# The gated cross-attention block with a routed expert layer: pieces of each step in another order on every engine, router, ranks and lists in the PSUM bank of the transposes

## The chip, the cores and the metric

The kernel runs on one core of one Trainium2 chip. The metric is the device time of one execution in microseconds. TensorE is called PE here, VectorE DVE, ScalarE ACT, GpSimd POOL and SyncE SP, as in the profile.

## The reference, cut to what matters

There are 32 sequences of 128 tokens with 128 features, and a context of 77 rows of 96 features for each. A first block adds `tanh(g_xattn[0])` times a cross-attention block, a second adds `tanh(g_ffn[0])` times a layer of eight experts:

```python
x = x + tanh(g_xattn[0]) * xattn(layernorm(x), ctx, ...)
x = x + tanh(g_ffn[0]) * experts(layernorm(x), router_w, w1, b1, w2, b2)
```

The cross-attention block takes the best 32 of 77 scores for every token and head, averages the four heads, makes scales and shifts from the result (FiLM) before and after a long convolution, and ends in

```python
xt = x_text + y
h = layernorm(xt, g_ffn, b_ffn)
xt = xt + gelu(h @ W1 + b1) @ W2 + b2          # 128 -> 512 -> 128
return layernorm(xt, g_norm_out, b_norm_out)
```

The expert layer normalises once more, computes eight logits per token, takes the two best experts, and sums their outputs with weights from the softmax of the logits:

```python
logits = x_flat @ router_w.T
top_w, top_idx = top_k(softmax(logits), 2)
h = relu(x_flat @ w1[e].T + b1[e])             # 128 -> 512, per expert
y = h @ w2[e].T + b2[e]                        # 512 -> 128
```

## The kernel before, in words

The first half (up to about 324 us) computes attention, FiLM and the convolution. The change doesn't touch it. The second half, which this document is about, works on N = 8 blocks of four sequences (512 token rows) each, and then on tiles of 128 rows that all go to one expert.

**A block's pieces** (the functions with names in `_b`). `xt_add_b` and `xt_stats_b` (DVE) build `xt` and its statistics. `norm_factors` (POOL, lines 691 to 697) raises the variances to the power -0.5 and multiplies, two small instructions; it serves all three norms. `n1_b` (ACT) normalises, `tr1_b` (PE) transposes into PSUM bank 0, `tr1ev_b` (ACT) evicts. `up_b` (PE) and `gelu_b` (ACT) make the 512 hidden features in four parts, `down_b` (PE) sums them into PSUM bank 3 in two halves of the block. `xt2_add_b` and `xt2_stats_b` (DVE), `n2_b` (ACT), `x1_add_b` and `x1_stats_b` (DVE) finish the first block's output and start the third norm. `n3_b` and `high_b` (ACT), `low_b` (DVE) write the normalised rows as a pair of half-precision parts into a row buffer. `tr3_b` (PE, bank 0), `tr3ev_b` (ACT), `route_b` (PE) and `logit_b` (DVE) make the logits, and `choose_b` (DVE, lines 852 to 879) picks the two experts and counts them.

**Ranks and lists.** `rank_b` (PE) counts, with matrices of ones, how many rows before each row went to the same expert. `slots_b` (DVE, lines 897 to 906) turns that into a place in the buffer XS in HBM. `scatter_b` (POOL, line 914) sends a block's rows there with eight indirect DMAs, `rows(0, ..)` to `rows(7)` in `pool_step`. After each block from the second on, `count_pe`, `list_dve` (lines 994 to 1042), `list_pe` and `list_ev_dve` write a list of the next tiles: which expert and which place in XS. Router, ranks, counts and lists use bank 3, the bank of `down_b`.

**A tile's pieces** (names in `_c`). SP loads 128 rows of XS (`load_c`). `turn_c` (PE, line 1077) transposes them, `turn_ev_c` (ACT) evicts, `dest_c` (DVE) works out the destination. `up_c` (PE, lines 1099 to 1106), `high_c` (ACT, 1126) and `low_c` (DVE, 1130) make the hidden features as two half-precision parts, `down_c` (PE, 1116 to 1119) multiplies back, `yev_c` (DVE, 1138) evicts into a ring of four buffers and `scatter_c` (POOL, 1144) sends the result to YP in HBM by indirect DMA. `yev_c` of tile j waits until the scatter of tile j - 4 has landed.

**The order.** It is written out by hand. There are eleven steps, i = 0 to 10, and every engine runs its own program of a step (`pe_step`, `act_step`, `dve_step`, `pool_step`, lines 1216 to 1356). Step i works on block i up to its second norm, block i - 1 up to its third, block i - 2 up to the choice of experts, and block i - 3 in ranks, slots, scatter and list. Steps 5 to 10 also work on the eight tiles of group i - 4, which may use the rows of blocks 0 to i - 4. The last 23 tiles run after step 10. Each engine takes its instructions in the order written and waits on semaphores in between.

**What lets a group start.** SP (lines 1498 to 1504) waits until all eight rows of every block up to g have landed and until the list of group g is there, before it loads the first tile of group g:

```python
for s in range(XW_RING):
    sp.wait_ge(sent_of[s], 16 * 2 * GROUP * len(range(s, g + 1, XW_RING)))
sp.wait_ge(st3.list_ready, 3 * g)
for j in range(first, end):
    ...
    load_c(sp, j, places[j % 4])
```

The rows of block g are scattered in step g + 3, and group g is worked on in step g + 4. In between, `x1_stats_b` of block i - 1 (DVE) signals `s3`, for which POOL's `norm_factors(.., mv3, rs3, ..)` waits.

Of the kernel before, what the change touches and what calls it, by code (L numbers as in the profile page):

```python
# [83 lines left out]
def build(nc, t, out):  # L84
    with ExitStack() as ctx:
# [748 lines left out]
        def route_b(eng, i):  # L834
            wait(eng, st2.tr3ev, i, 1, 1)
            wait(eng, st2.logit, i, 1, 0)
            wait(eng, st2.gate_prod, i, 1, 0)
            eng.wait_ge(st2.xt2, min(i + 3, N))
            if i - 1 in LISTS:
                eng.wait_ge(st3.list_ready, 3 * (i - 1))  # L840
            for j in range(GROUP):
                last = nc.tensor.matmul(PS[:, 3, j * E:(j + 1) * E], x3T[:, j * T:(j + 1) * T], RW[:, :], start=True,
                                        stop=True)
            last.then_inc(st2.route, 1)

# [35 lines left out]
        def rank_b(eng, i):  # L881
            wait(eng, st2.gate_hot, i, 2, 2)
            wait(eng, st2.gate_sum, i, 2, 0)
            wait(eng, st2.gate_prod, i, 1, 0)
            of = picked.rearrange("p (j e) -> p j e", e=E)
            o = PS[:, 3, 64:64 + GROUP * E]
# [3 lines left out]
            for j in range(GROUP - 1):  # L890
                left_b = GROUP - 1 - j
                last = nc.tensor.matmul(PS[:, 3, 64 + (j + 1) * E:64 + GROUP * E], ones16[:, :],
                                        of[:, j:j + 1, :].to_broadcast([128, left_b, E]), start=False,
                                        stop=j == GROUP - 2, skip_group_check=True)
            last.then_inc(st2.rank, 1)

        def slots_b(eng, i):
            wait(eng, st2.rank, i, 1, 1)
            nc.vector.tensor_tensor(product.rearrange("p (k n) -> p k n", k=2), onehot,
                                    PS[:, 3, 64:64 + GROUP * E].unsqueeze(1).to_broadcast([128, 2, GROUP * E]),  # L900
# [87 lines left out]
        def count_pe(eng, g):  # L988
            eng.wait_ge(st2.gate_sum, 2 * (g + 1))
            eng.wait_ge(st2.logit, g + 1)  # L990
            nc.tensor.matmul(PS[:, 3, 128:128 + E], ones16[:, :], so_far[:, (g + 1) % 2, :], start=True, stop=True,
                             skip_group_check=True).then_inc(st3.count, 1)

        def list_dve(eng, g):
# [10 lines left out]
            counts = PS[:, 3, 128:128 + E]  # L1005
# [40 lines left out]
        def list_pe(eng, g):  # L1046
            first, end = LISTS[g]
            eng.wait_ge(st3.list_diag, 2 * g)
            nc.tensor.matmul(PS[:, 3, 256:256 + 2 * (end - first)], ones16[:, :], diag[:, 0:2 * (end - first)], start=True,
                             stop=True, skip_group_check=True).then_inc(st3.list_bcast, 1)  # L1050

        def list_ev_dve(eng, g):
# [3 lines left out]
            nc.vector.tensor_scalar(list_i[0:1, LIST + first:LIST + end], PS[0:1, 3, 256 + m:256 + 2 * m], float(TS), None,  # L1056
                                    ALU.mult).then_inc(st3.list_ready, 1)
            nc.vector.tensor_scalar(list_i[0:1, first:end], PS[0:1, 3, 256:256 + m], float(E - 1), None,
                                    ALU.min).then_inc(st3.list_ready, 1)
            nc.vector.tensor_copy(expert_of[:, first:end], PS[:, 3, 256:256 + m]).then_inc(st3.list_ready, 1)  # L1060
# [155 lines left out]
        def pe_step(eng, i, expert):  # L1216
# [21 lines left out]
            if i < N:  # L1238
                down_b(eng, i, (0, 1))
            tile(3)  # L1240
            if i < N:
                down_b(eng, i, (2, 3))
            if i + 1 < N:
                tr1_b(eng, i + 1)
# [9 lines left out]
        def act_step(eng, i):  # L1254
# [10 lines left out]
            if i < N:  # L1265
                gelu_b(eng, i, (2, 3))
            tile(0)
            if i + 1 < N:
                n1_b(eng, i + 1)
            tile(1)  # L1270
            if 1 <= i <= N:
                n2_b(eng, i - 1)
            tile(2)
            if 2 <= i < N + 2:
                n3_b(eng, i - 2)
            tile(3)
            if i + 1 < N:
                tr1ev_b(eng, i + 1)
            tile(4)
            if 2 <= i < N + 2:  # L1280
                high_b(eng, i - 2)
# [5 lines left out]
        def dve_step(eng, i):  # L1287
# [13 lines left out]
            if i + 2 < N:  # L1301
                xt_add_b(eng, i + 2)
            tile(1)
            if i - 3 in LISTS:
                list_ev_dve(eng, i - 3)
            if i + 2 < N:
                xt_stats_b(eng, i + 2)
            tile(2)
            if 1 <= i <= N:
                x1_add_b(eng, i - 1)  # L1310
            tile(3)
            if 1 <= i <= N:
                x1_stats_b(eng, i - 1)
            if i < N:
                xt2_add_b(eng, i)
# [12 lines left out]
        def pool_step(eng, i):  # L1328
# [287 lines left out]
        def _(act):  # L1616
# [65 lines left out]
            tr1ev_b(act, 0)  # L1682
            for i in range(STEPS):
# [245 lines left out]
```

## Time and profile before

| | us |
|---|---|
| three executions: median, lowest, highest | 688.43, 687.58, 690.77 |
| profiled execution: its own time | 689.71 |
| its span | 687.9 |
| PE, DVE busy | 462.8 (67%), 488.6 (71%) |
| ACT, POOL busy | 278.7 (41%), 346.2 (50%) |
| mean granted TensorE clock | 0.792 of full |

Times in the rows count from the start of the span. An engine's busy time leaves out semaphore waits and the gap after a DMA that it issues, so 50% on POOL is less than the time in which its queue is taken. A row of the timeline gives the start, the duration, the engine, the line, the tiles and, in brackets, how long the engine stood idle before it and what it waited for. An arrow reads "out <- in".

### The profile page before, as it was taken

The numbers are of one execution on the slowest core, as the hardware profiler recorded it, in microseconds if no ns is written. First come the engines' busy times: TensorE is split into PE (matmuls) and PEld (weight loads), VectorE is DVE, ScalarE is ACT, GpSimd is POOL, SyncE is SP. The second block draws the span as 40 slices with busy tenths as digits, with TensorE's granted clock in tenths as the row PEclk, the third lists the DMA queues.
The fourth block names the chain that finished last, engine by engine and source line by source line (L and its number), as shares of the span: only waits on it lengthen the run. The fifth ranks groups of instructions, "written<-read, shape, count | busy, mean of one in ns | idle before, by whom it ended". The sixth has DMA issues, their size and how long they took to land.

```text
span 687.9 us, 14472 instructions
## 1 busy us (share of the span) xinstructions
PE 462.8 (67%) x3710; PEld 336.9 (49%) x3710; DVE 488.6 (71%) x2923; ACT 278.7 (41%) x658; POOL 346.2 (50%) x438
## 2 busy tenths in 40 slices
PE   0526275577956877778576766959795767879940
PEld 0424245264553633558354442838484655757730
DVE  7948999999999999512478684756575747535538
ACT  5705264351644533321466552627261534334410
POOL 6997358374473730353322564564555656624420
PEclk9857597875878659775689876989897978989985
DMA  4000053725610000001600002020202122222137
GB/s 132 22 2 14 1 98 67 145 53 91 115 29 7 0 1 0 0 5 32 241 1 0 21 32 55 22 75 24 70 29 67 41 67 71 83 71 56 47 124 264
DMA packets 58742, 39.13 MB, mean 57 GB/s; under 512 B 40185, under 2 KB 52537, under 8 KB 58425
## 3 DMA queue, kind: packets, MB, share of 16 engines
q1 hardware_dynamic: 52912, 28.27, 16.9%
q0 software_dynamic: 4320, 8.92, 3.9%
q10 hardware_dynamic: 1448, 1.19, 0.7%
q8 instruction: 31, 0.51, 0.3%
q14 instruction: 31, 0.25, 0.1%
HBM read 26.22 MB, written 12.14 MB: 56 GB/s over the span
## 4 chain that ended last, share of the span: by engine, by line
DVE 33%; PE 28%; issue 12%; POOL 12%; DMA 8%; ACT 4%; SPq 2%; DVEq 0%; POOLq 0%; ACTq 0%
DVE top L388 8%; DVE Y L392 6%; DVE left_odd L392 5%; PE PS L745 5%; PE PS L767 3%; PE PS L1116 3%; POOL TOEP L1544 3%; DVE X L1153 2%; DMA XS<-XIN 2%; POOL YP L1144 2%; DVE Y L408 2%; PE PS L1099 2%; PE PS L1104 2%; DMA TOEP<-XS 2%; PE PS L1106 2%
## 5 line engine op out<-in xcount | busy, mean ns | idle before, releaser
L1144 POOL DMA_INDIRECT YP<-TOEP x71 | 69.2, 974 | 92.0 <-DVE TOEP L1091 57.5
L1130 DVE SCALAR_TENSOR_TENSOR TOEP<-PS,TOEP 128x512 f16<-128x512 f32 x71 | 49.1, 691 | 80.5 <-ACT TOEP L1126 80.5
L445 PE MATMUL PS<-ident,Y 128*77 128x128 f32 x256 | 45.7, 361 | 51.3 <-POOL Y L434 51.3
L914 POOL DMA_INDIRECT XS<-XIN x64 | 62.7, 979 | 24.8 <-issue 17.7
L445 PEld LDWEIGHTS PS<-ident,Y 128*77 128x77 f32 x256 | 44.2, 212 | 53.4 <-issue 48.4
L1126 ACT ACTIVATE TOEP<-PS 128x512 f16<-128x512 f32 x71 | 42.3, 596 | 54.5 <-PE PS L1106 53.4
L1106 PE MATMUL PS<-TOEP 128*128 128x128 f16 x284 | 61.8, 235 | 0.0
L1104 PE MATMUL PS<-TOEP 128*128 128x128 f16 x284 | 61.4, 235 | 0.0
L1105 PE MATMUL PS<-TOEP 128*128 128x128 f16 x284 | 60.6, 231 | 0.0
L1116 PE MATMUL PS<-TOEP 128*128 x284 | 56.2, 278 | 5.7 <-DVE TOEP L1138 4.6
L392 DVE MATCH_REPLACE8 Y<-top,Y 128x77 f32<-128x77 f32 x256 | 53.9, 220 | 0.0
L695 POOL TENSOR_TENSOR rs<-mv,mhalf 128x4 f32<-128x4 f32 x24 | 26.4, 1099 | 53.3 <-DVE mv L687 36.8
L388 DVE MAX8 top<-Y 128x8 f32<-128x77 f32 x320 | 52.0, 222 | 0.0
L1117 PE MATMUL PS<-TOEP 128*128 x284 | 51.8, 222 | 0.0
L1085 ACT ACTIVATE TOEP<-PS 128x256 f16<-128x256 f16 x71 | 27.0, 381 | 58.9 <-PE PS L1077 58.9
L745 PE MATMUL PS<-xlT,W1g 128*128 128x512 f32 x64 | 46.3, 873 | 6.5 <-ACT TOEP L752 4.4
L417 ACT ACTIVATE Y<-Y,neg_max 128x77 f32<-128x77 f32 x128 | 35.2, 348 | 32.0 <-DVE neg_max L395 32.0
L477 PE MATMUL PS<-WF,CT 128*128 128x512 f32 x64 | 45.6, 802 | 0.0
L286 ACT ACTIVATE xl<-X,rs 128x128 f32 (+1 forms) x32 | 13.2, 481 | 78.1 <-POOL rs L272 46.0
L1077 PE MATMUL PS<-ident,TOEP 128*128 128x128 f16 x142 | 21.7, 240 | 30.1 <-DMA TOEP<-XS 28.4
L752 ACT ACTIVATE TOEP<-PS,b1p 128x512 f32<-128x512 f32 x32 | 21.8, 687 | 48.8 <-PE PS L745 48.5
L392 DVE MATCH_REPLACE8 left_odd<-top,left_odd 128x77 f32<-128x77 f32 x192 | 40.5, 220 | 0.0
(279 smaller groups left out, 1393.3 us busy)
## 6 DMA issues: line engine op xcount, KB each, us to landing
TOEP<-kpad SPq DMA_DIRECT2D x8, 1024.0 KB, 9.3
TOEP<-XS SPq DMA_DIRECT2D x71, 65.0 KB, 1.9
TOEP<-in_E SPq DMA_DIRECT2D x2, 2048.0 KB, 11.2
FO<-YP SPq DMA_DIRECT2D x8, 512.0 KB, 6.6
X<-in_x SPq DMA_DIRECT2D x8, 256.0 KB, 6.5
out<-X SPq DMA_DIRECT2D x8, 256.0 KB, 3.4
YP<-TOEP POOLq DMA_INDIRECT x71, 2.3
XS<-XIN POOLq DMA_INDIRECT x64, 2.4
```

The source lines that it names most:

```text
L388: nc.vector.max(top[:, r, j, :], src).then_inc(st.max_done, 1)
L392: nc.vector.match_replace(l[:, j, :], top[:, r, j, :], src, PICKED).then_inc(repl_done, 1)
L445: last = nc.tensor.matmul(PS[0:G, 3, j * T:(j + 1) * T], A[:, h, j, :], ident[:, :], start=h == 0, stop=h == H - 1)
L745: nc.tensor.matmul(PS[:, 1 + c % 2, :], W1g[:, c * 128:(c + 1) * 128], hT[:, :], start=True, stop=True).then_inc(st2.up, 1)
L914: nc.gpsimd.indirect_dma_start(out=XS.ap(), out_offset=bass.IndirectOffsetOnAxis(ap=slots[:, s, n:n + 1], axis=0), in_=xrow[:, s, n % GROU ...
L1104: nc.tensor.matmul(o, w[0], x[0], start=False, stop=False, skip_group_check=True)
L1105: nc.tensor.matmul(o, w[0], x[1], start=False, stop=False, skip_group_check=True)
L1106: last = nc.tensor.matmul(o, w[1], x[0], start=False, stop=c == CH - 1, skip_group_check=True)
L1116: nc.tensor.matmul(o, h[0], E2s[:, bass.ds(e, 1), c, :], start=c == 0, stop=False, skip_group_check=True)
L1117: nc.tensor.matmul(o[:, D:], h[1], E2s[:, bass.ds(e, 1), c, 0:D], start=False, stop=c == CH - 1, skip_group_check=True)
L1130: nc.vector.scalar_tensor_tensor(out=hids_flat[:, j % HS_RING, 1, :], in0=PS[:, 4 + j % 2, :], scalar=0.0, in1=hids_flat[:, j % HS_RING, 0 ...
L1144: nc.gpsimd.indirect_dma_start(out=YP.ap(), out_offset=bass.IndirectOffsetOnAxis(ap=dest[:, j:j + 1], axis=0), in_=ys[:, j % YS_RING, :], ...
```

## The change

It puts the pieces of each step in another order on PE, ACT, DVE and POOL, and moves router, ranks, counts and lists from PSUM bank 3 to bank 0, with the waits that belong to it.

- **PE**: the transposes for the next block stand right after the ups; the first half of `down_b` after tile 0, counts and ranks after tile 1 (at the head only in the last step), the second half of `down_b` behind them; `list_pe` after tile 3.
- **ACT**: the eviction of the next block's transposes stands right after the gelus; `n2_b` after tile 0, `n3_b` after tile 1, `high_b` after tile 2, and `n1_b`, now two blocks ahead, after tile 3.
- **DVE**: `xt_add_b` stands first; slots and list after tile 1 and `x1_add_b` (at the head only in the last step); `x1_stats_b` after tile 2; the list's eviction and the second norm's adds and statistics after tile 3; `low_b` after tile 4.
- **POOL**: the first norm's factors, tile 0, the third norm's factors, tile 1, rows 0 to 3, tile 2, rows 4 and 5, tile 3, the second norm's factors, rows 6 and 7, then tiles 4 to 7. In the last step rows 0 to 5 stand first.

```diff
 def tr1_b:
-            wait(eng, st2.tr3ev, i, 1, -3)
+            wait(eng, st2.logit, i, 1, -3)
 def down_b:
-                wait(eng, st2.logit, i, 1, -2)
-                wait(eng, st2.gate_prod, i, 1, -2)
-                if i - 3 in LISTS:
-                    eng.wait_ge(st3.list_ready, 3 * (i - 3))
 def tr3_b:
+            wait(eng, st2.gate_prod, i, 1, 0)
+            if i - 1 in LISTS:
+                eng.wait_ge(st3.list_ready, 3 * (i - 1))
 def route_b:
-            wait(eng, st2.gate_prod, i, 1, 0)
-            eng.wait_ge(st2.xt2, min(i + 3, N))
-            if i - 1 in LISTS:
-                eng.wait_ge(st3.list_ready, 3 * (i - 1))
 def rank_b:
+            eng.wait_ge(st2.tr1ev, min(i + 5, N))
 def count_pe:
+            eng.wait_ge(st2.tr1ev, min(g + 5, N))
 def pe_step:
-            if i - 3 in LISTS:
-                count_pe(eng, i - 3)
-            if i >= 3:
-                rank_b(eng, i - 3)
+            if i == STEPS - 1:
+                ranks()
             if i < N:
                 up_b(eng, i, (0, 1))
             if g is not None:
                 begin_pe(eng, g, expert)
             if i < N:
                 up_b(eng, i, (2, 3))
+            if i + 1 < N:
+                tr1_b(eng, i + 1)
             tile(0)
+            if i < N:
+                down_b(eng, i, (0, 1))
             tile(1)
+            if i < STEPS - 1:
+                ranks()
+            if i < N:
+                down_b(eng, i, (2, 3))
+            tile(2)
+            tile(3)
             if i - 3 in LISTS:
                 list_pe(eng, i - 3)
...
 def dve_step:
-            if i >= 3:
-                slots_b(eng, i - 3)
-            if i - 3 in LISTS:
-                list_dve(eng, i - 3)
+            if i == STEPS - 1:
+                places()
+            if i + 2 < N:
+                xt_add_b(eng, i + 2)
             if g is not None:
                 begin_dve(eng, g)
             tile(0)
             if i + 2 < N:
+                xt_stats_b(eng, i + 2)
             tile(1)
+            if 1 <= i <= N:
+                x1_add_b(eng, i - 1)
+            if i < STEPS - 1:
+                places()
+            tile(2)
+            if 1 <= i <= N:
+                x1_stats_b(eng, i - 1)
+            tile(3)
+            if i < N:
+                xt2_add_b(eng, i)
...
 def pool_step:
-            rows(0, 1, 2)
-            tile(0)
+            if i == STEPS - 1:
+                rows(0, 1, 2, 3, 4, 5)
             if i + 2 < N:
                 norm_factors(eng, i + 2, mv1, rs1, st2.s1, st2.r1, st2.n1)
-            tile(1)
-            rows(3, 4)
-            tile(2)
+            tile(0)
             if 1 <= i <= N:
                 norm_factors(eng, i - 1, mv3, rs3, st2.s3, st2.r3, st2.n3)
+            tile(1)
+            if i < STEPS - 1:
+                rows(0, 1, 2, 3)
+            tile(2)
+            if i < STEPS - 1:
+                rows(4, 5)
             tile(3)
-            rows(5, 6)
-            tile(4)
             if i < N:
                 norm_factors(eng, i, mv2, rs2, st2.s2, st2.r2, st2.n2)
+            rows(6, 7)
+            tile(4)
             tile(5)
-            rows(7)
             tile(6)
             tile(7)
```

`ranks()` is `count_pe` and `rank_b` of block i - 3, `places()` is `slots_b` and `list_dve` of block i - 3. Before the loop ACT now also does `n1_b` of block 1.

## Rows read from the trace of the kernel before

**Rows 1.** Waits between 457 and 490.5 us: us in total, times, longest
```profile
PE PS L1077 <- DMA TOEP<-XS: 4.9, 2, 4.3
```

**Rows 2.** Timeline of PE, first transposes of a group of tiles
```profile
422.14 0.28 PE L1077 MATMUL PS<-ident,TOEP 128*128 128x128 f16 x2 [2.27 <-DMA TOEP<-XS]
...
458.98 0.39 PE L1077 MATMUL PS<-ident,TOEP 128*128 128x128 f16 x2 [4.33 <-DMA TOEP<-XS]
...
492.08 0.28 PE L1077 MATMUL PS<-ident,TOEP 128*128 128x128 f16 x2 [1.43 <-DMA TOEP<-XS]
...
525.31 0.39 PE L1077 MATMUL PS<-ident,TOEP 128*128 128x128 f16 x2 [5.19 <-DMA TOEP<-XS]
...
554.76 0.39 PE L1077 MATMUL PS<-ident,TOEP 128*128 128x128 f16 x2 [5.87 <-DMA TOEP<-XS]
...
579.86 0.39 PE L1077 MATMUL PS<-ident,TOEP 128*128 128x128 f16 x2 [2.23 <-DMA TOEP<-XS]
...
605.92 0.40 PE L1077 MATMUL PS<-ident,TOEP 128*128 128x128 f16 x2 [4.47 <-DMA TOEP<-XS]
```

**Rows 3.** Timeline of POOL, the last row of a block (steps 4, 6, 8, 9, 10)
```profile
417.07 1.03 POOL L914 DMA_INDIRECT XS<-XIN  x1 [0.55 <-DVE XIN L905]
...
487.37 0.96 POOL L914 DMA_INDIRECT XS<-XIN  x1 [0.30 <-issue]
...
549.39 0.96 POOL L914 DMA_INDIRECT XS<-XIN  x1 [0.30 <-issue]
...
575.18 0.96 POOL L914 DMA_INDIRECT XS<-XIN  x1 [0.30 <-issue]
...
601.03 0.96 POOL L914 DMA_INDIRECT XS<-XIN  x1 [0.30 <-issue]
```

**Rows 4.** Timeline of POOL in step 6, around two pairs of factors
```profile
477.47 1.04 POOL L695 TENSOR_TENSOR rs<-mv,mhalf 128x4 f32<-128x4 f32 x1 [2.53 <-DVE mv L687]
...
479.33 1.04 POOL L1144 DMA_INDIRECT YP<-TOEP  x1 [0.54 <-issue]
...
483.19 0.96 POOL L1144 DMA_INDIRECT YP<-TOEP  x1 [0.30 <-issue]
...
486.03 1.03 POOL L1144 DMA_INDIRECT YP<-TOEP  x1 [0.54 <-DVE XIN L863]
```

**Rows 5.** Timeline of DVE: evictions of tile 1 (steps 5 to 9), 475.64 of tile 3
```profile
435.08 0.41 DVE L1138 TENSOR_REDUCE TOEP<-PS 128x128 f32<-128x256 f32 x1
...
469.52 0.42 DVE L1138 TENSOR_REDUCE TOEP<-PS 128x128 f32<-128x256 f32 x1
...
475.64 0.41 DVE L1138 TENSOR_REDUCE TOEP<-PS 128x128 f32<-128x256 f32 x1
...
502.33 0.41 DVE L1138 TENSOR_REDUCE TOEP<-PS 128x128 f32<-128x256 f32 x1
...
534.41 0.42 DVE L1138 TENSOR_REDUCE TOEP<-PS 128x128 f32<-128x256 f32 x1
...
563.13 0.42 DVE L1138 TENSOR_REDUCE TOEP<-PS 128x128 f32<-128x256 f32 x1
```

**Rows 6.** Timeline of DVE: third norm's adds and statistics; slots and list
```profile
472.13 0.68 DVE L792 TENSOR_TENSOR xl<-xl,row_params 128x512 f32<-128x512 f32 x1
...
475.97 0.86 DVE L681 BATCH_NORM_STATS2 stats<-X 128x6 f32<-128x128 f32 x4
...
477.22 0.17 DVE L687 TENSOR_SCALAR mv<-mv 128x4 f32<-128x4 f32 x1
...
487.46 0.22 DVE L899 TENSOR_TENSOR XIN<-XIN,PS 128x64 f32<-128x64 f16 x1
...
491.06 0.17 DVE L1040 SCALAR_TENSOR_TENSOR XIN<-XIN 128x8 f32<-128x8 f32 x1
```

**Rows 7.** Timeline of PE: one half of a block's down
```profile
471.32 2.05 PE L767 MATMUL PS<-W,TOEP 128*128 128x128 f32 x16
```

**Rows 8.** Timeline of ACT: the high part of E1
```profile
345.53 3.61 ACT L1160 ACTIVATE TOEP<-TOEP 128x4096 f16<-128x4096 f32 x1
```

More of the change, by code:

```diff
@@ L836, in route_b @@
             wait(eng, st2.logit, i, 1, 0)
-            wait(eng, st2.gate_prod, i, 1, 0)
-            eng.wait_ge(st2.xt2, min(i + 3, N))
-            if i - 1 in LISTS:
-                eng.wait_ge(st3.list_ready, 3 * (i - 1))
             for j in range(GROUP):
-                last = nc.tensor.matmul(PS[:, 3, j * E:(j + 1) * E], x3T[:, j * T:(j + 1) * T], RW[:, :], start=True,
+                last = nc.tensor.matmul(PS[:, 0, j * E:(j + 1) * E], x3T[:, j * T:(j + 1) * T], RW[:, :], start=True,
                                         stop=True)
@@ L891, in rank_b @@
                 left_b = GROUP - 1 - j
-                last = nc.tensor.matmul(PS[:, 3, 64 + (j + 1) * E:64 + GROUP * E], ones16[:, :],
+                last = nc.tensor.matmul(PS[:, 0, 64 + (j + 1) * E:64 + GROUP * E], ones16[:, :],
                                         of[:, j:j + 1, :].to_broadcast([128, left_b, E]), start=False,
@@ L990, in count_pe @@
             eng.wait_ge(st2.logit, g + 1)
-            nc.tensor.matmul(PS[:, 3, 128:128 + E], ones16[:, :], so_far[:, (g + 1) % 2, :], start=True, stop=True,
+            eng.wait_ge(st2.tr1ev, min(g + 5, N))
+            nc.tensor.matmul(PS[:, 0, 128:128 + E], ones16[:, :], so_far[:, (g + 1) % 2, :], start=True, stop=True,
                              skip_group_check=True).then_inc(st3.count, 1)
@@ L1003, in link @@
                 eng.wait_ge(st3.list_chain, n)
-            counts = PS[:, 3, 128:128 + E]
+            counts = PS[:, 0, 128:128 + E]
             eng.wait_ge(st3.count, g)
@@ L1048, in list_pe @@
             eng.wait_ge(st3.list_diag, 2 * g)
-            nc.tensor.matmul(PS[:, 3, 256:256 + 2 * (end - first)], ones16[:, :], diag[:, 0:2 * (end - first)], start=True,
+            nc.tensor.matmul(PS[:, 0, 256:256 + 2 * (end - first)], ones16[:, :], diag[:, 0:2 * (end - first)], start=True,
                              stop=True, skip_group_check=True).then_inc(st3.list_bcast, 1)
@@ L1055, in list_ev_dve @@
             eng.wait_ge(st3.list_bcast, g)
-            nc.vector.tensor_scalar(list_i[0:1, LIST + first:LIST + end], PS[0:1, 3, 256 + m:256 + 2 * m], float(TS), None,
+            nc.vector.tensor_scalar(list_i[0:1, LIST + first:LIST + end], PS[0:1, 0, 256 + m:256 + 2 * m], float(TS), None,
                                     ALU.mult).then_inc(st3.list_ready, 1)
-            nc.vector.tensor_scalar(list_i[0:1, first:end], PS[0:1, 3, 256:256 + m], float(E - 1), None,
+            nc.vector.tensor_scalar(list_i[0:1, first:end], PS[0:1, 0, 256:256 + m], float(E - 1), None,
                                     ALU.min).then_inc(st3.list_ready, 1)
-            nc.vector.tensor_copy(expert_of[:, first:end], PS[:, 3, 256:256 + m]).then_inc(st3.list_ready, 1)
+            nc.vector.tensor_copy(expert_of[:, first:end], PS[:, 0, 256:256 + m]).then_inc(st3.list_ready, 1)
         def ring(eng, sems, j, size):
@@ L1221, in tile, with ranks @@
                     tile_pe(eng, g, n, expert)
-            if i - 3 in LISTS:
-                count_pe(eng, i - 3)
-            if i >= 3:
-                rank_b(eng, i - 3)
+            def ranks():
+                if i - 3 in LISTS:
+                    count_pe(eng, i - 3)
+                if i >= 3:
+                    rank_b(eng, i - 3)
+            if i == STEPS - 1:
+                ranks()
             if i < N:
@@ L1266, in act_step @@
                 gelu_b(eng, i, (2, 3))
+            if i + 1 < N:
+                tr1ev_b(eng, i + 1)
             tile(0)
-            if i + 1 < N:
-                n1_b(eng, i + 1)
-            tile(1)
             if 1 <= i <= N:
                 n2_b(eng, i - 1)
+            tile(1)
+            if 2 <= i < N + 2:
+                n3_b(eng, i - 2)
             tile(2)
             if 2 <= i < N + 2:
-                n3_b(eng, i - 2)
+                high_b(eng, i - 2)
             tile(3)
-            if i + 1 < N:
-                tr1ev_b(eng, i + 1)
+            if i + 2 < N:
+                n1_b(eng, i + 2)
             tile(4)
             if 2 <= i < N + 2:
-                high_b(eng, i - 2)
                 tr3ev_b(eng, i - 2)
@@ L1301, in dve_step @@
             if i + 2 < N:
-                xt_add_b(eng, i + 2)
+                xt_stats_b(eng, i + 2)
             tile(1)
+            if 1 <= i <= N:
[8 more added lines that the diff above has]
+                xt2_add_b(eng, i)
             if i - 3 in LISTS:
                 list_ev_dve(eng, i - 3)
[L1306 to L1315, printed above, removed]
-            tile(4)
             if i < N:
                 xt2_stats_b(eng, i)
-            tile(5)
+            tile(4)
             if 2 <= i < N + 2:
                 low_b(eng, i - 2)
+            tile(5)
             tile(6)
@@ L1682, in _ @@
             tr1ev_b(act, 0)
+            n1_b(act, 1)
             for i in range(STEPS):
```

24 lines of the change are left out of this document (11 added, 13 removed).

## The prediction

> **What bounds the kernel now.** I read the page first, then the waits of each stage, then the timelines of PE, POOL and DVE over one step. The page shows no engine full: PE 67%, DVE 71%, POOL 50%. The waits of a tiled step say where the end is decided: PE stands 4.3 us in one piece at the head of the step until the first rows of the next group of experts' tiles come back from HBM [rows 1]. Call B(i) the start of that first transpose of step i (i = 5 to 10, and F for the closing run of 23 tiles). It reads 422.14, 458.98, 492.08, 525.31, 554.76, 579.86 and 605.92 [rows 2], so the steps last 36.8, 33.1, 33.2, 29.5, 25.1 and 26.1 us.
>
> What releases B is in POOL's queue. Each step scatters the eight rows of one block into XS, and SP may load tiles of the group only when all eight have landed. The last of the eight starts at 417.07, 487.37, 549.39, 575.18 and 601.03 [rows 3]; B follows 5.07, 4.71, 5.37, 4.68 and 4.89 us later, 4.9 on average. So the step is "B to POOL's last row, plus 4.9", and every order of work has to be judged by when POOL gets to that row.
>
> POOL's queue is in order and nearly full. An indirect DMA takes 0.96 and another 0.30 passes before the next: 1.26 each [rows 3], sixteen in a step. A pair of normalising factors costs 1.86 from its start to the next DMA (477.47 to 479.33), and 1.58 when it is slipped between two DMAs (483.19 to 486.03 is 2.84, less 1.26) [rows 4]. The first row of rows 4 also shows what happens when the queue's head is not ready: POOL stood 2.53 us before the factors of the third norm, while the tile whose scatter stood behind them had been evicted at 475.64 to 475.97 [rows 4, 5]. Its scatter left at 479.33 all the same.
>
> **The POOL order, the heart of the change.** Before, three rows, tile 0, the first factors, tile 1, two more rows and tile 2 all stand ahead of the third norm's factors. In the new order only the first factors and tile 0 do. Tile 1 and all eight rows stand behind them. Those factors wait for `x1_stats_b`, which DVE does after tile 2. Let P be its end. After P POOL has: the factors 1.86; tile 1, rows 0 to 3, tile 2, rows 4 and 5, tile 3, nine DMAs, 11.4; the second norm's factors 1.58 (steps 5 to 7 only); row 6, 1.26; then row 7 starts. That is P + 16.1 in steps 5 to 7 and P + 14.5 in step 8, and the next B is 4.9 later.
>
> Break-even against the 28.4 us from B(6) to the last row (458.98 to 487.37) is P at B + 12.3.
>
> **Where P falls.** DVE's new order is tile 0, (the first norm's statistics), tile 1, `x1_add_b`, the slots and the list, tile 2, `x1_stats_b`. Pieces after tile 1's eviction: `x1_add_b` two tensor_tensors, 472.13 on, 1.4; slots and list 487.46 to 491.23, 3.8 [rows 6]; tile 2's share, one low part 0.7 and one eviction 0.4 with gaps, 1.2; statistics 475.97 to 477.39, 1.45 [rows 6]. Together 7.85.
>
> Tile 1's eviction ended (start of the row plus 0.33) at B + 13.3, 10.9, 10.6, 9.4 and 8.7 in steps 5 to 9 [rows 2, 5]. The new PE order puts half of `down_b` (2.05 busy, about 1.9 in the queue [rows 7]) and four transposes (about 0.45, estimate from four fp32 passes of 128 columns beside the sixteen of rows 7) ahead of tile 1. In step 5 most of that hides, because the three adds of `xt_add_b` that used to hold DVE there have moved ahead: +0.7. Step 6: +2.1, a little of it under ScalarE's part. Step 7 has no next transpose: +1.6. Steps 8 and 9 have no dense work on PE: 0. So P is B + 21.8, 20.8, 20.0 and 17.3 in steps 5 to 8, all well past 12.3.
>
> Steps then last: 5: 21.8 + 16.1 + 4.9 = 42.8 (+6.0). 6: 20.8 + 21.0 = 41.8 (+8.7). 7: 20.0 + 21.0 = 41.0 (+7.8). 8: 17.3 + 14.5 + 4.9 = 36.7 (+7.3).
>
> Step 9 has no third-norm factors. Tile 1's scatter starts at B + 8.7, the slots are ready half a microsecond later; ten DMAs later, at B + 21.4, row 7 starts: 26.3 (+1.2).
>
> Step 10 keeps ranks and slots at its head and puts six rows at once, then four tiles, then the last two rows, so row 7 no longer waits for tiles 4 and 5. From the first row (about B + 2.4, as DVE has the gating before the slots) row 7 is eleven DMAs on: B + 16.4, and loads land by B + 21.3. Now PE is late instead: its own tile 7 ended at 601.4, B + 21.6, and I put it 0.7 later. F comes at B + 22.3 (before 26.1): -3.8. With no wait PE also starts the closing run at full clock: a pair of transposes takes 0.39 after a wait of 5.19 and 0.28 after one of 1.43 [rows 2]; for the first tile that is another -0.8 (estimate: half of its 1.7 us of PE work).
>
> **Before the tiles (steps 0 to 4).** Here the change does help PE. The first transpose's eviction no longer waits behind `down_b`, so the split of E1 on ScalarE starts near 342.5 instead of 345.53 [rows 8], and everything to the first router result comes about 3 us sooner. PE then no longer waits for the choice of experts before its next ups. But the same knot is tied: the third norm's statistics of step 3 end near 387.6; POOL's factors and six rows (1.86 + 7.6) put the second factors of step 3 near 398.5; the second norm, `x1_add_b` (401.6), slots and list (405.3) and statistics put P(4) at 406.7. Six rows, two pairs of factors and row 6 later (1.86 + 7.6 + 1.58 + 1.26 = 12.3) row 7 starts at 419.1; before it was 417.07 [rows 3]. B(5): +2.0. From below: if the 3 us are kept to the end, -3; from above, if ScalarE and DVE meet badly twice, +5. The middle stands on the queue pieces, so I take it.
>
> **Edits at nothing.** The bank of the router, ranks, list and counts changes no instruction's size. It moves waits: `down_b` loses three; `rank_b` and `count_pe` wait for the next step's transpose to be evicted, which ScalarE does before tile 0, so it is done; `tr3_b` waits for the previous block's slots and list. The list is evicted after tile 3 on DVE, about P + 2.3, as PE comes to `tr3_b` (about P + 2): 0 to 0.5, behind it tiles 5 to 7 that have 6 us to spare. If that cover went, each microsecond would first eat the spare. SP needs the list as well, at P + 2.3 against rows that land past P + 18. `n1_b` two blocks ahead, `n2_b`, `n3_b` and `high_b` earlier on ScalarE fill waits for PE. During the list PE has half of `down_b`, tile 2 and an up, some 4.5 us, then stands about 3 us for tile 2's eviction: new idle time, but PE's five tiles after P need 11 us and the next B comes 21 us after P. DVE's evictions of tiles 6 and 7 wait for ring slots whose scatters land at P + 10.6 and P + 14.4: inside the step too.
>
> **Sum.** +2.0 + 6.0 + 8.7 + 7.8 + 7.3 + 1.2 - 3.8 - 0.8 = +28.4. The profiled execution took 689.7 (span 687.9), 1.3 above the median of 688.4. 689.7 + 28.4 - 1.3 = 716.8; I say 717.
>
> **Rivals.**
> *Rows land early and the heads of the steps close up (faster).* The place is POOL's row 7: in the written order it stands before tile 4's scatter, where it stood behind tile 5's. If P came by B + 8, steps 5 to 8 would each gain 4.3 (12.3 - 8), 17 together, and step 10's 4.6 come on top: 688.4 - 22 + 1 = 667. It decides once P is before B + 12.3. For it: PE's waits of rows 1 and 2 are exactly what would go. Against it: tile 1's eviction alone ends at B + 9.4 at best with a third norm in the step, and 7.85 of DVE work follow before P [rows 5, 6].
> *No change.* POOL's fixed load is 16 x 1.26 + 2 x 1.58 + 1.86 = 25 us; if the POOL idle time at each head were only shifted, and the dense stage kept its 3 us, the cases would cancel: 686 to 692. It needs P near B + 12.3 too, say DVE's list hidden behind tiles; the list's chain is serial, 3.8 us in the row.
> *PE becomes late through its clock.* New idle of 3 us in mid-step and 8 at its head. The same two transposes take 0.39 after waits of 4.33, 5.19, 5.87 and 4.47 and 0.28 after one of 1.43; after waits of 2.2 to 2.3 both are seen [rows 2]. If tiles 3 to 7 ran at half clock (1.2 instead of 2.4 GHz), five tiles at about 1.7 us more would bring PE's 11 us after P to 19.5 of the 21 there are; a little more in three or four steps gives 2 to 4 each: 724 to 733.
> The Trainium skill, in TensorE: Matmul & The Clock Gate, section A second HAM failure mode: psum-queue depth-cycling, says that short idle times between groups of matmuls can keep the clock swinging between half and full. By that rule the tiles after the list would be slow in every step and this rival the likely one; the trace bears it out for waits above 4 us and leaves it open at 2.2 [rows 2].
> *The change does not do what it says*: waits keep every edge in the same sense, and the orders are fixed by the program; I see nothing that undoes them.
>
> **Chances.** Forecast (705 to 724) 0.76; clock rival 0.10; no change 0.05, half of it within 0.5% (3.4 us, about what a measurement of this kernel can tell from none) and half a few microseconds slower; faster 0.09. The range reaches from the forecast's foot, widened by the dense stage's lower bound, to the clock rival: 700 to 731. Faster 0.09, within 0.5% 0.03, slower 0.88.
>
> **What would show it.** Right: B's spaced 40 to 43 us for steps 5 to 7 and about 37 for step 8; POOL idle 10 us or more before L695 of the third norm in each, then without a gap to row 7; row 7 before four YP scatters; B(5) near 424; nearly no PE wait before F. Wrong: B spacing of 27 to 31, or POOL issuing rows before the third norm's factors; B(5) before 420 if the dense stage keeps its gain; PE busy up to B if the clock decides.

## The result and the profile after

The kernel after the change takes 722.17 us (721.45 to 723.15, four runs) against 688.0 before (687.19 to 690.77, four runs beside it): ratio 1.049, 95% interval 1.0457 to 1.0523. Its profiled execution took 721.45 with a span of 719.6; before, 689.71 and 687.9. The medians are 34.2 apart and the two spans 31.7, because the execution profiled after is the fastest of its four and the one before lies 1.7 above its median.

First the page's totals and three of its groups of section 5: busy time, mean ns of one, then the idle time just before the group and what ended it.

```profile
span 719.6 us, 14464 instructions
PE 470.3 (65%) x3710; PEld 343.7 (48%) x3710; DVE 486.8 (68%) x2923; ACT 279.4 (39%) x658; POOL 352.0 (49%) x438
...
L1113 PE MATMUL PS<-TOEP 128*128 x284 | 58.8, 287 | 30.4 <-DVE TOEP L1135 29.6
...
L695 POOL TENSOR_TENSOR rs<-mv,mhalf 128x4 f32<-128x4 f32 x24 | 31.0, 1290 | 94.5 <-DVE mv L687 90.7
...
L1135 DVE TENSOR_REDUCE TOEP<-PS 128x128 f32<-128x256 f32 x71 | 29.5, 415 | 19.0 <-DMA YP<-TOEP 16.2
```

No engine has more instructions to do (PE 3710, POOL 438, as before), though PE is busy 7.5 us longer, at a mean granted clock of 0.774 for 0.792, and POOL 5.8. POOL stands 90.7 us ahead of normalising factors (L695) for DVE's statistics (36.8 before). PE's wait for DVE's evictions has grown (29.6, from 4.6), and DVE's wait for ring slots of scattered tiles is new (16.2).

POOL's timeline over step 6, start, duration, and in brackets the idle time before with what ended it. It answers to [rows 4] and to the second row of [rows 3]:

```profile
474.21 0.96 POOL L1141 DMA_INDIRECT YP<-TOEP  x1 [8.11 <-DVE TOEP L1088]
485.52 1.04 POOL L695 TENSOR_TENSOR rs<-mv,mhalf 128x4 f32<-128x4 f32 x1 [10.36 <-DVE mv L687]
...
487.36 1.03 POOL L1141 DMA_INDIRECT YP<-TOEP  x1 [0.52 <-issue]
488.70 0.97 POOL L910 DMA_INDIRECT XS<-XIN  x1 [0.31 <-issue]
...
502.04 0.97 POOL L910 DMA_INDIRECT XS<-XIN  x1 [0.30 <-issue]
```

The queue stands 10.36 us before the third norm's factors; then it runs without a gap to row 7 at 502.04. PE gets the next tiles 4.77 us later, after 5.50 us of idle time, and the pair of transposes takes 0.40 (PE's timeline; answers to [rows 2]):

```profile
506.81 0.40 PE L1074 MATMUL PS<-ident,TOEP 128*128 128x128 f16 x2 [5.50 <-DMA TOEP<-XS]
```

Where the factors wait for P, in DVE's timeline of step 7 (answers to [rows 5, 6]): tile 1's eviction, the two products of `x1_add_b`, slots, list to L1037, tile 2, statistics.

```profile
520.18 0.41 DVE L1135 TENSOR_REDUCE TOEP<-PS 128x128 f32<-128x256 f32 x1
520.51 0.68 DVE L788 TENSOR_TENSOR xl<-xl,row_params 128x512 f32<-128x512 f32 x1
521.22 0.69 DVE L791 TENSOR_TENSOR X<-X,xl 128x512 f32<-128x512 f32 x1
521.83 0.21 DVE L895 TENSOR_TENSOR XIN<-XIN,PS 128x64 f32<-128x64 f16 x1
...
525.40 0.17 DVE L1037 SCALAR_TENSOR_TENSOR XIN<-XIN 128x8 f32<-128x8 f32 x1
...
526.57 0.41 DVE L1135 TENSOR_REDUCE TOEP<-PS 128x128 f32<-128x256 f32 x1
526.90 0.86 DVE L681 BATCH_NORM_STATS2 stats<-X 128x6 f32<-128x128 f32 x4
...
528.15 0.16 DVE L687 TENSOR_SCALAR mv<-mv 128x4 f32<-128x4 f32 x1
```

From 520.51, where tile 1's eviction has ended, to 528.31 is 7.8 us; the prediction had put 7.85.

All of it by steps. The B's after (starts of each step's first transpose) are 421.94, 464.98, 506.81, 549.84, 586.11, 614.20 and 637.49.

| | predicted, change | measured | change |
|---|---|---|---|
| B(5) | +2.0 | 421.94 | -0.2 |
| step 5 | 42.8, +6.0 | 43.04 | +6.2 |
| step 6 | 41.8, +8.7 | 41.83 | +8.7 |
| step 7 | 41.0, +7.8 | 43.03 | +9.8 |
| step 8 | 36.7, +7.3 | 36.27 | +6.8 |
| step 9 | 26.3, +1.2 | 28.09 | +3.0 |
| step 10 | 22.3, -3.8 | 23.29 | -2.8 |
| closing run | -0.8 | 82.1 | +0.1 |

The right column adds up to 31.6 and the spans differ by 31.7; predicted were 28.4. Not every sign that the prediction named came: the queue's wait for the third norm's factors was 10.36 and 10.59 us in steps 6 and 7, but 7.22 in step 5 and 8.62 in step 8 (10 or more had been named for each), B(5) was 421.94 and not near 424, and PE did wait before F.

### The profile page after: what moved, and what is told of

The parts are those of the page before. It is cut to its first block, busy times and chain, and to the rows that moved or that the text cites. A ratio compares the mean times of both kernels' runs of the same rounds, so it can differ in the third digit from the quotient of the medians.

```text
span 719.6 us, 14464 instructions
## 1 busy us (share of the span) xinstructions
PE 470.3 (65%) x3710; PEld 343.7 (48%) x3710; DVE 486.8 (68%) x2923; ACT 279.4 (39%) x658; POOL 352.0 (49%) x438
## 3 DMA queue, kind: packets, MB, share of 16 engines
q1 hardware_dynamic: 52912, 28.27, 16.1%
## 4 chain that ended last, share of the span: by engine, by line
DVE 36%; PE 21%; POOL 18%; issue 13%; DMA 6%; ACT 4%; SPq 1%; DVEq 0%; POOLq 0%; ACTq 0%
DVE top L388 8%; DVE left_odd L392 6%; DVE Y L392 6%; POOL XS L910 5%; POOL YP L1141 3%; DMA XS<-XIN 3%; POOL TOEP L1557 2%; DVE Y L408 2%; PE PS L745 2%; DVE X L1150 2%; POOL rs L695 2%; PE PS L1113 2%; DMA TOEP<-XS 2%; PE PS L1096 2%; PE PS L1101 2%
## 5 line engine op out<-in xcount | busy, mean ns | idle before, releaser
L1113 PE MATMUL PS<-TOEP 128*128 x284 | 58.8, 287 | 30.4 <-DVE TOEP L1135 29.6
L695 POOL TENSOR_TENSOR rs<-mv,mhalf 128x4 f32<-128x4 f32 x24 | 31.0, 1290 | 94.5 <-DVE mv L687 90.7
L910 POOL DMA_INDIRECT XS<-XIN x64 | 64.7, 1011 | 21.7 <-issue 19.8
L1103 PE MATMUL PS<-TOEP 128*128 128x128 f16 x284 | 63.3, 240 | 0.0
L1101 PE MATMUL PS<-TOEP 128*128 128x128 f16 x284 | 63.1, 240 | 0.0
L1102 PE MATMUL PS<-TOEP 128*128 128x128 f16 x284 | 62.4, 237 | 0.0
L1114 PE MATMUL PS<-TOEP 128*128 x284 | 54.1, 227 | 0.0
L1113 PEld LDWEIGHTS PS<-TOEP 128*128 128x128 f16 x284 | 29.0, 102 | 41.0 <-issue 33.0
L477 PE MATMUL PS<-WF,CT 128*128 128x512 f32 x64 | 47.2, 828 | 0.0
L1135 DVE TENSOR_REDUCE TOEP<-PS 128x128 f32<-128x256 f32 x71 | 29.5, 415 | 19.0 <-DMA YP<-TOEP 16.2
```

The source lines that it names most:

```text
L910: nc.gpsimd.indirect_dma_start(out=XS.ap(), out_offset=bass.IndirectOffsetOnAxis(ap=slots[:, s, n:n + 1], axis=0), in_=xrow[:, s, n % GROU ...
L1101: nc.tensor.matmul(o, w[0], x[0], start=False, stop=False, skip_group_check=True)
L1102: nc.tensor.matmul(o, w[0], x[1], start=False, stop=False, skip_group_check=True)
L1103: last = nc.tensor.matmul(o, w[1], x[0], start=False, stop=c == CH - 1, skip_group_check=True)
L1113: nc.tensor.matmul(o, h[0], E2s[:, bass.ds(e, 1), c, :], start=c == 0, stop=False, skip_group_check=True)
L1114: nc.tensor.matmul(o[:, D:], h[1], E2s[:, bass.ds(e, 1), c, 0:D], start=False, stop=c == CH - 1, skip_group_check=True)
```

## The experiments

**POOL's order alone.** The kernel before with the `pool_step` of after; nothing else.

```diff
-rows(0, 1, 2); tile(0); r1; tile(1); rows(3, 4); tile(2); r3; tile(3); rows(5, 6); tile(4); r2; tile(5); rows(7)
+r1; tile(0); r3; tile(1); rows(0, 1, 2, 3); tile(2); rows(4, 5); tile(3); r2; rows(6, 7); tile(4); tile(5)
```

(r1, r3, r2 stand for the three calls of `norm_factors`; step 10's own order came along.)

> The kernel before with POOL's order alone taken from the kernel after; ranks, slots and list stay at the head of the step. Queue theory: the steps are again P + 21.0 (P + 19.4 in step 8). In the trace of before P stood at B + 20.8, 18.45, 18.6 and 15.55 in steps 5 to 8, so they last 41.8, 39.5, 39.6 and 35.0 (+5.0, +6.4, +6.4, +5.6); B(5) comes 6.7 later (P 410.9 + 13 + 4.9), step 9 +1.2, step 10 -3. Sum +28: 716 (709 to 722). Rival (the late slots and list on DVE are the cause, POOL's order alone is harmless): 686 to 692.

Measured: 714.52 us (713.22 to 718.95), ratio 1.0404 (1.0345 to 1.0464). The steps last 40.49, 39.58, 40.21, 35.25, 27.45 and 23.14. POOL's timeline in step 6 (B = 464.60):

```profile
483.21 1.04 POOL L695 TENSOR_TENSOR rs<-mv,mhalf 128x4 f32<-128x4 f32 x1 [8.59 <-DVE mv L687]
485.05 1.02 POOL L1144 DMA_INDIRECT YP<-TOEP  x1 [0.52 <-issue]
486.38 0.97 POOL L914 DMA_INDIRECT XS<-XIN  x1 [0.30 <-issue]
...
499.39 0.97 POOL L914 DMA_INDIRECT XS<-XIN  x1 [0.30 <-issue]
```

P at B + 18.6, row 7 at P + 16.2: the sum holds with the other P. B(5), at 424.11, is only 2.0 later than before where 6.7 were expected; step 9 is 1.1 longer than expected. POOL's order suffices to lose 27 us, though slots and list are made as early as before.

**POOL's order taken back.** The kernel after with the `pool_step` of before (the diff above the other way round).

> The kernel after with POOL's order alone taken back to that of before. Queue theory: it gives little back, because DVE makes the slots only after tile 1 (about B + 15.4 in step 6), and then twelve DMAs (15.1) and two pairs of factors (3.2) stand ahead of row 7: B + 33.8, next B at 38.7 or up to 41 if the later third factors hold ScalarE and PE. Steps 5 to 7 -2 to -4 each, step 8 -1, step 9 +2, step 10 +3: 717 (712 to 724). Rival (the place of the rows in POOL's queue is the whole cause, as in before): 690 to 697.

Measured: 722.41 us (721.29 to 722.65), ratio 1.0497 (1.0451 to 1.0544): in sum nothing comes back. The queue now stands at its first row instead (POOL's timeline, step 6, B = 466.75):

```profile
481.81 0.96 POOL L910 DMA_INDIRECT XS<-XIN  x1 [16.47 <-DVE XIN L901]
...
491.63 1.49 POOL L695 TENSOR_TENSOR rs<-mv,mhalf 128x4 f32<-128x4 f32 x1
```

Slots at B + 15.1 (expected 15.4); row 7 at 501.99, B + 35.2 (expected 33.8). Against the kernel after, steps 5 to 8 are 1.3, 2.0, 3.3 and 1.7 us shorter (41.74, 39.85, 39.71 and 34.55), while steps 9 and 10 are 3.8 and 2.2 longer and B(5) is 3.1 later, 1.8 of it in code that the change doesn't touch: the zero is a balance. "The rows' place in POOL's queue is the whole cause" falls. There are two causes, either of which is enough.

**The late slots alone.** First the kernel that this one needs as its base, with every order of before and only the bank and its waits:

```diff
 def tr1_b(eng, i):
-    wait(eng, st2.tr3ev, i, 1, -3)
+    wait(eng, st2.logit, i, 1, -3)
+    wait(eng, st2.gate_prod, i, 1, -3)
+    if i - 4 in LISTS:
+        eng.wait_ge(st3.list_ready, 3 * (i - 4))
```

> The kernel before with every order of before, and only router, ranks, counts and lists in the bank of the transposes, with the waits that this needs (the first transposes wait for the slots and the list, the third norm's for the same of the block before). Both theories that put the loss in the orders: 688 (686 to 690). Rival, the shared bank costs by its waits: 692 or more.

Measured: 690.17 us (689.18 to 692.85, ten runs), ratio 1.0021 (0.9996 to 1.0046). The steps of its profile are those of before up to step 8 (36.84, 33.11, 33.31, 29.46): the bank is free, as costed.

Then in it:

```diff
 PE:  -ranks at the head      +count, ranks behind tile(1); list_pe behind tile(3)
 DVE: -slots, list at the head +slots, list behind tile(1); list_ev_dve behind tile(3)
```

> The kernel with the shared bank and the orders of before (bank_only, 690), with the ranks, slots and list alone moved as in the kernel after: on PE and DVE behind tile 1 in every step, the list's product and its eviction behind tile 3. POOL's order is that of before. Queue theory: the slots are ready near B + 11.5, rows 0 to 2 and tile 0 wait for them, the third norm's factors go at P near B + 22.3 (P of before 18.5 plus the 3.8 of slots and list) and row 7 stands 9.7 behind these factors: B + 32, next B at 36.9. Steps 5 to 8 +3 to +4 each, steps 9 and 10 +4: 711 (704 to 718), so the late slots cost about 20 by themselves while POOL's order alone cost 27, and the two don't add up to the 34 of both. Rival, the late slots are covered: 688 to 694.

Measured: 710.97 us (706.09 to 711.98), ratio 1.0333 (1.0277 to 1.0389). The total came as expected, its parts not quite. POOL in step 6 (B = 455.13):

```profile
468.01 0.95 POOL L913 DMA_INDIRECT XS<-XIN  x1 [14.19 <-DVE XIN L904]
...
478.10 1.04 POOL L695 TENSOR_TENSOR rs<-mv,mhalf 128x4 f32<-128x4 f32 x1
...
488.01 0.96 POOL L913 DMA_INDIRECT XS<-XIN  x1 [0.30 <-issue]
```

The slots came at B + 12.9, not 11.5, and the factors did not wait for P at all (it came at B + 21.0): eight DMAs stood ahead of them. Step 6 lasts 38.2 for 36.9 expected; steps 5 to 10 are 2.6, 5.1, 3.5, 4.3, 4.4 and 6.3 over those of the bank alone, 26 in all. B(5), at 415.68, is 5.1 us earlier than there, so that 21 are left between the spans (709.0 and 688.2). That gain before the tiles was not expected. This edit also takes count and ranks off the head of PE's step; where that was tried with the rows at the head (below), B(5) came 5.2 earlier too. That it is the same gain is likely, not shown. Alone the two causes cost 24 and 27 us against the kernel before (686.70 and 687.91 beside them), together with the rest of the change 34: each makes the queue stand near its head, and the time in which it stands for one is not lost again to the other.

**P earlier.** The kernel after, DVE alone:

```diff
     x1_add_b(eng, i - 1)
+    x1_stats_b(eng, i - 1)
     places()
     tile(2)
-    x1_stats_b(eng, i - 1)
     tile(3)
```

> The kernel after with the third norm's statistics on DVE ahead of the slots, the list and tile 2. Queue theory: P comes 5.0 earlier (slots and list 3.8, tile 2's pieces 1.2) in steps 5 to 8 and 3.8 in step 4, row 7 stays P + 16.1 or so, and every us goes to the end: -24, 698 (694 to 704). Rival, PE late through its clock: P earlier gives under half, 711 or more. Rival, the slots decide and not P: rows 0 to 3 then wait for the slots and little is won, 715 to 722.

Measured: 698.89 us (695.66 to 700.77), ratio 1.0169 (1.0123 to 1.0216). The steps last 37.00, 36.99, 37.16 and 32.03: 6.0, 4.8, 5.9 and 4.2 less than after, for 5.0 expected; the factors start 5.7, 4.5, 5.7 and 4.6 earlier after B. In POOL's timeline of step 6 (B = 456.18) row 7 stands 16.2 behind the factors' start:

```profile
472.22 1.04 POOL L695 TENSOR_TENSOR rs<-mv,mhalf 128x4 f32<-128x4 f32 x1 [5.65 <-DVE mv L687]
...
488.41 0.97 POOL L910 DMA_INDIRECT XS<-XIN  x1 [0.30 <-issue]
```

Within half a microsecond, one microsecond of P is one microsecond of the step; neither rival holds.

**PE with less to do.** The kernel after, in `up_c`:

```diff
+if j < LISTS[N - 1][0] and j % PART >= 4:
+    last = nc.tensor.matmul(o, w[0], x[0], start=False, stop=c == CH - 1, ...)
+    continue
```

> The kernel after with TensorE's work cut in the second half of each step: tiles 4 to 7 of the step's groups (not the closing run) leave out the two correction products of their first layer, 8 matmuls of 12. Queue theory: PE has time to spare after P, nothing but step 10 (PE's own tile 7 ends it) moves: 721 (718 to 723). Rival, PE late through its clock: four tiles a step lighter in steps 5 to 10 give 1.5 to 3 each, 704 to 713.

Measured: 720.43 us (719.87 to 722.87), ratio 1.0485 (1.0436 to 1.0535). POOL's waits for P are the same to a hundredth, 10.36 and 10.60 in steps 6 and 7 (10.36 and 10.59 after), and rows 7 are 41.94, 42.88 and 36.74 apart (41.97, 42.89 and 36.27 after). PE's clock doesn't decide the second half of these steps. Only steps 9 and 10 are shorter (27.2 for 28.1, 21.7 for 23.3).

**The rows ahead of the third norm's factors.** The kernel after, POOL alone:

```diff
 tile(0)
-r3
 tile(1)
 rows(0, 1, 2, 3)
-tile(2)
-rows(4, 5)
+r3
+rows(4, 5, 6, 7)
+tile(2)
 tile(3)
 r2
-rows(6, 7)
```

> The kernel after with POOL's rows ahead: first factors, tiles 0 and 1, rows 0 to 3, third factors, rows 4 to 7, tiles 2 and 3, second factors, tiles 4 to 7. Queue theory: slots are ready near B + 15.4, rows 0 to 3 fill the wait for P (B + 20.5), row 7 starts at B + 26.2 and the next tiles land at B + 31; but tile 2's scatter is now behind row 7 and its slot of the ring free only at B + 31.5, so tiles 6 and 7 hold the step at 32 to 34. Steps 5 to 7 -9 to -10, step 8 -7, step 9 -2, dense -3: 683 (674 to 691). Rival, the rows' place is not the cause: 715 or more.

Measured: 685.67 us (681.78 to 688.23, ten runs), ratio 0.9937 (0.9909 to 0.9966). Row 7 of step 6 is at 482.76, B + 26.0 (expected 26.2), and the steps last 37.16, 33.94, 30.92 and 27.20. DVE does wait for a ring slot there, as expected, and its timeline shows it at tile 6:

```profile
486.37 0.42 DVE L1135 TENSOR_REDUCE TOEP<-PS 128x128 f32<-128x256 f32 x1 [1.65 <-DMA YP<-TOEP]
```

Rows moved past one wait bring 36 us (722.17 less 685.67), more than the 34 that the whole change had cost. The total is as expected (683), the parts less so: step 5 came back by 5.9 instead of 9 to 10, step 7 by 12.1, and step 10 is 2.4 longer.

**All rows at the head.** The kernel before, POOL alone:

```diff
-rows(0, 1, 2)
+rows(0, 1, 2, 3, 4, 5, 6, 7)
```

(and no rows later in the step)

> The kernel before with all eight rows at the head of POOL's step, ahead of tile 0. Queue theory: rows start when the slots are ready (457.90 in step 6), row 7 at 466.7 instead of 487.4, the next tiles land by B + 13 and PE's wait at each head (4 to 6 us in five steps) goes: 668 (660 to 680). The scatter of tile 0 moves from B + 9 to about B + 14, its slot is free at B + 18, and tile 4 is evicted near there, so little is lost. Rival, ring slots and later factors take the gain: 682 to 690.

Measured: 659.74 us (658.23 to 663.12), ratio 0.9596 (0.955 to 0.9642), more than expected, just below the foot of the range (660). B's are 415.38, 448.32, 477.52, 504.31, 527.70, 551.00 and 575.29; row 7 leaves 26.4 us (step 5) to 11.5 us (step 10) ahead of the B that needs it, and no wait of PE for loads is left in the steps. The rival (ring slots and later factors take the gain) falls: in step 6 POOL does stand 3.83 us before the third factors and nobody behind them is missed.

**The new dense orders on top of it.** The kernel after with slots, ranks and list at the head, the list's product ahead of the first transposes, all rows at POOL's head:

```diff
 PE:   +ranks at the head; +list_pe ahead of tr1_b     -ranks behind tile(1); -list_pe behind tile(3)
 DVE:  +slots, list at the head; +list_ev_dve ahead of tile(0)
 POOL: +rows(0 to 7); tile(0); r1; tile(1); tile(2); r3; tile(3); tile(4); r2; tile(5) ...
```

> The kernel after (bank and orders) with ranks, slots and list back at the head of the step on PE and DVE, the list evicted before tile 0, and all eight rows at the head of POOL's step, then tile 0, first factors, tiles 1 and 2, third factors, tile 3, second factors and the rest. Queue theory: no row waits for a norm, PE decides; to the gain of the rows at the head come the earlier first transposes: 664 (655 to 676). Rival, the new dense order itself is worth nothing or costs: the same as the rows at the head alone, or 2 to 5 more.

Measured: 669.15 us (668.72 to 669.84), ratio 0.9719 (0.9679 to 0.9758): 9.4 us *slower* than the rows alone. The kernel's new dense orders are worth less than nothing once the rows are early. B(5) is 4.7 us later (420.11 for 415.38), 2.1 of it in code that the change doesn't touch, and among the steps the largest part is step 6, 32.74 against 29.20. PE's timelines show the second pair of dense ups there (four instructions), first this kernel, then the one with the rows alone:

```profile
456.57 3.02 PE L748 MATMUL PS<-xlT,W1g 128*128 128x512 f32 x4
```

```profile
451.46 1.95 PE L745 MATMUL PS<-xlT,W1g 128*128 128x512 f32 x4
```

The same work at a lower granted clock: 0.64 in the stretch of the first, 1.00 in that of the second. These ups are 1.1 of the 3.5 us; what in the order makes PE slow there wasn't tried apart.

**PE's first wait.** The rows at POOL's head, and on PE:

```diff
-count_pe; rank_b
 up_b(eng, i, (0, 1))
+count_pe; rank_b
```

(steps 3 to 7; later steps have no ups and stay)

> The kernel with the rows at the head of POOL's step (660), with count and ranks on PE behind the first half of the dense ups instead of ahead of them in steps 3 to 7, so that PE doesn't stand idle for DVE's choice of experts (1 to 2.9 us at the head of each step). If PE is now the bound, 1.5 to 2 us in three to five steps come back: 654 (650 to 658). Rival, the slots and list that come 2 us later on DVE hold its first low part and PE's first down: 659 to 664.

Measured: 646.83 us (645.86 to 650.57), ratio 0.9433 (0.9386 to 0.948), 40 under the kernel before (686.70 beside it), and below the expected range (650 to 658). The rows alone stood at 659.74 beside 689.37, so the ranks' place is worth 10 to 13 us where some 6 were expected; the spans of the two profiles, 656.4 and 644.4, differ by 12.0. Around the head of step 6, PE's timeline with the rows alone:

```profile
445.07 0.18 PE L991 MATMUL PS<-V_next,AT 128*128 128x8 f16 x1 [1.69 <-DVE V_next L878]
...
445.30 3.23 PE L745 MATMUL PS<-xlT,W1g 128*128 128x512 f32 x4
```

and with the ranks behind the first ups:

```profile
437.56 1.94 PE L745 MATMUL PS<-xlT,W1g 128*128 128x512 f32 x4
439.41 0.18 PE L991 MATMUL PS<-V_next,AT 128*128 128x8 f16 x1
```

The wait of 1.69 goes, and the first pair of ups (four instructions) takes 1.94 instead of 3.23. The granted clock says the same (it is the third value from the end of a line; the other times are each engine's busy us). Rows alone, the wait and then the pair of ups:

```profile
443.40:445.30 1.90, 0.23 (x7) 0.23 (x7) 1.76 (x15) 0.00 (x0) 0.56 (x1) 1.00 0.12 39
445.30:448.50 3.20, 3.20 (x11) 1.20 (x8) 2.66 (x17) 0.69 (x1) 2.26 (x3) 0.59 0.11 36
```

Ranks moved, the pair of ups:

```profile
437.56:439.50 1.94, 1.94 (x8) 0.73 (x6) 1.80 (x17) 0.69 (x1) 0.75 (x1) 1.00 0.21 68
```

Of the 12.0 between the spans, B(5) has 5.2 (410.21 for 415.38), before any tile. Steps 5 to 7 have 3.5, 2.2 and 0.4, and 0.9 is left for the rest up to F.

## Why the prediction came out as it did

The time (717 for 722.2, range 700 to 731; 28.4 us of loss for 34.2) and the mechanism held: an in-order queue on POOL, its head waiting for P, sixteen microseconds of DMAs behind it. What carried it was shown from four sides: POOL's order alone, P moved alone, PE lightened, rows moved past the wait. What it did not see is that the late slots alone would have cost nearly as much, by the same queue. Point by point:

- *P to row 7 to B.* Predicted 16.1 and 4.9. Measured in steps 5 to 7: 16.6 each, then 4.91, 4.77, 4.91; step 8: 14.6 (for 14.5) and 4.91. Factors start 0.1 behind P and the chain of DMAs has now and then a longer one (1.28).
- *Step 7, missed by 2.0.* The failed term is tile 1's eviction: predicted B + 12.2 (10.6 plus 1.6), measured B + 13.7, and P at B + 21.5 for 20.0; half a microsecond more lies in the rows behind. Two sizes are in it. First, PE's head: the 10.6 came from a step that had begun after a wait of 1.43, with a pair of transposes of 0.28; after, PE starts step 7 out of 5.50 us of idle time, with one of 0.40. Both kernels do the same work from B to the end of tile 0's last product. Before and after (granted clock the third value from the end):

```profile
492.08:499.86 7.78, 6.87 (x46) 4.16 (x47) 1.26 (x4) 3.54 (x7) 1.96 (x3) 0.78 0.31 80
```

```profile
506.81:515.45 8.64, 7.79 (x45) 4.66 (x45) 1.23 (x4) 3.54 (x8) 0.96 (x1) 0.59 0.25 66
```

  That is 0.9 us. Second, the half of `down_b`, put at 1.6: in PE's timeline it starts with a product for the bias (L758) that the sum had left out, and it is 2.3 us from the end of tile 0's product (515.45) to tile 2's transposes:

```profile
515.54 0.39 PE L758 MATMUL PS<-film_row,part_ones 33*128 33x512 f16 x1
515.85 2.05 PE L763 MATMUL PS<-W,TOEP 128*128 128x128 f32 x16
517.74 0.28 PE L1074 MATMUL PS<-ident,TOEP 128*128 128x128 f16 x2
```

  I had weighed a slower clock in the tiles behind P only, as a rival, where 6 us of spare cover it. It acts ahead of P, where nothing does. Step 5 also starts warm before (0.28 after 2.27) and out of 10.07 us of idle time after, and there the eviction came as predicted (B + 14.0); what made up for the colder start was not taken apart, so that hit may be luck.
- *Step 9, missed by 1.8.* Tile 1 is evicted at B + 9.3 (8.7): PE starts out of 7.32 us of idle time (5.87 before), and the granted clock is 0.66 from B to that eviction (0.73 before). Its scatter starts 0.4 behind that, ten DMAs took 13.0 for 12.6, and the loads came 5.46 behind row 7, not 4.9.
- *Step 10, missed by 1.0.* I had PE's own tile 7 ending last, at B + 22.3. PE was done at 635.7, B + 21.5; the rows were late. The chain of waits:

```profile
630.90 3.90 DMA XS<-XIN
...
635.47 1.97 DMA TOEP<-XS
...
637.49 0.41 PE PS L1074 x2
```

  Row 7 stood at B + 16.7 (16.4 predicted, though by other parts: the first row at B + 1.2 for 2.4, the eleven DMAs 15.5 for 13.9), but its data took 3.90 to land and the tiles came 6.59 behind the row. In the kernel with PE lightened the same stretch took 4.82. Why this one took so long stays open.
- *The closing run, -0.8, got +0.1.* It hung on PE not waiting before F. It waited 1.78, and its first pair took 0.40, as in [rows 2] after 4.47: a term resting on another term that failed.
- *B(5): +2.0 predicted, -0.2 measured*, right only against its own start. In code that the change doesn't touch, the first eviction of transposes (L739) starts at 330.99 here and at 333.31 before; in the experiments' profiles it lies between 331.11 and 333.95, whatever the orders. From there B(5) is 2.1 later. The step that fed it held too: the split of E1 starts 9.6 behind that eviction, for 12.2 before, 2.6 sooner where about 3 had been put. So the sum's 28.4 stands against 34.0 from that point, which is also what the medians differ by (34.2): the model missed 5.6, and the earlier start hid 2.3 of it.
- *Step 8.* 36.27 for 36.7; P at B + 16.7 for 17.3.
- *Edits at nothing.* The bank, in the orders of before: 690.17 for 689.37, shown. PE's stall in the list, 3 us put down: L1113 waited up to 3.4, 29.6 in all, and lightening PE behind it changed nothing.
- *The clock rival*, in the form I gave it, was wrong, but a clock cost is there on the other side of P, 0.9 us in step 7. The Trainium skill, TensorE: Matmul & The Clock Gate, section A second HAM failure mode: psum-queue depth-cycling, expects short idle times between groups of matmuls to cost clock. The traces agree at one place below the 2.2 us that I had left open: after an idle time of 1.69 the pair of ups took 3.23, without it 1.94.
- *The rival "rows land early"* was rejected for this order, rightly (it needed P by B + 12.3). The rows at the head bring 660, near the 667 it named, but by another way: there the rows no longer stand behind P at all.

## What to carry to other kernels

On an engine that both computes and starts transfers, look for the instruction that can wait longest and list what stands behind it; transfers on which another engine's next stage hangs go ahead of it, even where this lets the queue's other work slip. Two late inputs of one in-order queue need not add, and undoing one of them may show nothing: undo each from the kernel before as well as from the one after. When a wait ahead of TensorE is removed or added, price the first work behind it at the clock that the wait leaves, and not only the wait.

## What the runs showed of the hardware that was not expected

At one place a short wait of TensorE cost three quarters as much again as it lasted: the granted clock was 1.00 up to its end, and behind 1.69 us of idle time it was 0.59, so that the 1.94 us of ups took 3.23. The slow stretch needn't start at once: behind 1.43 us, at the head of step 7 of the kernel before, the pair of transposes still took 0.28, and the ups 2.7 us later took 3.50.

POOL's small power operation on 128 x 4 values, 1.04 us in the tiled steps, took 5.18 us beside a wide operation of DVE with two operands in SBUF. POOL's and DVE's timelines of the kernel after:

```profile
345.17 5.18 POOL L695 TENSOR_TENSOR rs<-mv,mhalf 128x4 f32<-128x4 f32 x1 [10.19 <-DVE mv L687]
```

```profile
345.05 4.43 DVE L1165 SCALAR_TENSOR_TENSOR TOEP<-TOEP 128x4096 f16<-128x4096 f32 x1
```

It starts just behind DVE's and ends 0.9 behind it. Each of the ten experiments' profiles has one such operation too, of 5.17 or 5.18, in the new dense orders behind the first of DVE's two wide operations and in the old ones behind the second. In the kernel before none of POOL's starts behind either (they run from 349.17 and 364.15), and the longest is 1.51. The Trainium skill, GPSIMD Engine Reference, section Key points, says that the two engines share their SBUF interfaces and that DVE instructions with two SBUF inputs contend there; these traces agree.
